# Routing weights of the second routed layer: spread over the partitions by DMA through DRAM instead of by TensorE products

**Trace summary.** The page is one execution under the profiler, slowest core; times in us unless marked ns, Lnnn a source line. Parts: engine busy times, 40 slices in busy tenths (PEclk is TensorE's granted clock), DMA queues, the critical chain, the costliest instruction groups (busy, mean ns, idle before and its releaser), DMA issues. The chain is left out here.

```text
span 1849.2 us, 26237 instructions
## 1 busy us (share of the span) xinstructions
PE 1545.9 (84%) x8357; PEld 1036.8 (56%) x8357; DVE 1263.7 (68%) x2824; ACT 885.1 (48%) x1615; POOL 207.6 (11%) x200
## 2 busy tenths in 40 slices
PE   6999998886999999988678999999999889756005
PEld 5777765554666665656456566566556455422005
DVE  4988965875677675576565666566655568677985
ACT  3666545763655554655423222322322277537752
POOL 3101012120000000214100000000000111010410
PEclk9999999997999999999989999999999999968557
DMA  4000003210000000521000000000000022000001
GB/s 162 1 1 0 1 1 122 51 43 1 1 1 1 0 1 1 186 55 51 14 1 1 1 1 1 1 0 0 1 1 1 13 68 51 24 0 0 0 0 46
DMA packets 23375, 41.73 MB, mean 23 GB/s; under 512 B 7709, under 2 KB 11165, under 8 KB 22238
## 3 DMA queue, kind: packets, MB, share of 16 engines
q1 hardware_dynamic: 23262, 40.32, 7.4%
HBM read 19.32 MB, written 2.10 MB: 12 GB/s over the span
## 5 line engine op out<-in xcount | busy, mean ns | idle before, releaser
L1012 DVE TENSOR_REDUCE mP_a<-psY_a 128x8 f32<-128x512 f32 x192 | 127.8, 687 | 98.2 <-PE psY_a L838 98.1
L1775 ACT ACTIVATE xsh_f<-xs_f 128x512 fp32r<-128x512 f32 x120 | 75.8, 632 | 198.1 <-DVE xs_f L2028 198.0
L756 ACT ACTIVATE probs_a<-psX_a 128x512 f32<-128x512 f32 x192 | 109.0, 595 | 126.2 <-PE psX_a L865 125.4
L2028 DVE TENSOR_TENSOR xs_f<-xT_f,psR_f 128x512 f32<-128x512 f32 x128 | 86.8, 686 | 78.2 <-PE psR_f L1847 75.1
L1891 PE MATMUL psX_f<-xs_f,wo_f2w 128*128 128x512 f32 x256 | 128.6, 594 | 0.0
L2028 DVE TENSOR_TENSOR xs_f<-aoT_f,psR_f 128x512 f32<-128x512 f32 x128 | 85.8, 684 | 61.7 <-PE psR_f L1847 61.5
L1555 DVE SCALAR_TENSOR_TENSOR g_f<-psU_f,cols_f1w,t_f 128x512 f32<-128x512 f32 (+1 forms) x104 | 77.9, 749 | 72.7 <-ACT t_f L1368 70.8
L2423 PE MATMUL ps_f<-wT_f,xq_f 128*128 128x128 f32 x192 | 24.1, 289 | 122.8 <-DVE xq_f L2444 122.8
L1368 ACT ACTIVATE t_f<-psU_f,cols_f1w 128x512 f32<-128x512 f32 (+1 forms) x104 | 71.1, 684 | 76.5 <-PE psU_f L1434 76.3
L1450 PE MATMUL psO_f<-h_f,w_f1w 128*128 128x512 f32 (+1 forms) x208 | 107.6, 599 | 0.0
L865 PE MATMUL psX_a<-xs_a,ks_a 128*128 128x256 f32 x384 | 85.4, 322 | 13.3 <-ACT xs_a L745 13.3
(11 more groups left out here) (450 smaller groups left out, 4088.7 us busy)
## 6 DMA issues: line engine op xcount, KB each, us to landing
xs_a<-qh_a SPq DMA_DIRECT2D x168, 64.0 KB, 2.0
xs_a<-ql_a SPq DMA_DIRECT2D x84, 64.0 KB, 2.0
xs_a<-probs_a SPq DMA_DIRECT2D x36, 64.0 KB, 2.0
x_sb<-in_x SPq DMA_DIRECT2D x1, 2048.0 KB, 7.9
out<-x_sb SPq DMA_DIRECT2D x1, 2048.0 KB, 6.3
w_f1w<-in_F_w SPq DMA_DIRECT2D x2, 792.0 KB
ctxT<-in_ctxT SPq DMA_DIRECT2D x1, 1024.0 KB, 12.2
maskf_a<-in_mask SPq DMA_DIRECT2D x8, 128.0 KB, 2.2
```

The source lines that it names most:

```text
L756: nc.scalar.activation(probs[:, b % 2, g, :, :], psX[g % 2][:].rearrange("p (e t) -> p e t", e=2), ACT.Exp, scale=float(dv) ** -0.5).then_ ...
L1012: nc.vector.tensor_reduce(mP[:, b % 2, h // 2, col:col + 8], psY[h % 2][:].rearrange("p (h k) -> p h k", h=8), axis=AX.X, op=ALU.max).then ...
L1775: nc.scalar.activation(xsh[:, e % RING, :], xs[:, e % RING, :], ACT.Copy).then_inc(s("x_high").sem, 1)
L2028: nc.vector.tensor_tensor(xs[:, e % RING, :], src, psR[e % 2][:], ALU.mult).then_inc(s("scaled").sem, 1)
```

**Old kernel.**

| What | Value |
|---|---|
| median of three runs | 1845.62 us (1844.71 to 1850.81) |
| profiled execution: its own time, its span | 1851.05 us, 1849.2 us |
| busy share of the span: TensorE, VectorE, ScalarE | 84%, 68%, 48% |
| the layer: first spreading product to last output product | 935.7 to 1462.0 us |
| stretch 1193 to 1223 us (q stage): busy TensorE, VectorE, ScalarE | 29.22, 21.15, 8.33 us of 30; granted clock 1.00 |
| stretch 1223 to 1257 us (mostly output stage): the same | 32.42, 20.58, 10.24 us of 34; granted clock 1.00 |
| VectorE, one scaling and one low half | 0.686 and 0.687 us |
| ScalarE, one high half; the copy of the output sums | 0.632 and 0.60 us |
| TensorE idle until a low half was there, whole layer | 4.9 us |
| one output stage: last output product done to first split product of expert 1 | 1252.33 to 1256.45 us |
| DMA share of the 16 engines in the layer | 0.00 |

**Task.**

```python
HID, HD, E, MIN_E = (128, 128, 16, 2)
B, T = (4, 256)
...
rw = _gating(hidden_states, sim_matrix, gates).reshape(b, t, E)
q = jnp.einsum('btc,ech,bte->bth', hidden_states, q_proj, rw)
k = jnp.einsum('btc,ech,bte->bth', hidden_states, k_proj, rw)
v = jnp.einsum('btc,ech,bte->bth', hidden_states, v_proj, rw)
...
attn = jax.nn.softmax(scores, axis=-1)
ao = jnp.einsum('bqk,bkh->bqh', attn, v)
out = jnp.einsum('bth,ehc,bte->btc', ao, o_proj, rw)
```

**Change tried.** The transposed weights stay in f32, 16 rows of 512, and are written to a DRAM buffer, one row of it for each iteration. From there the SyncE queue reads four experts at a time (2,048 numbers, 8 KB) into all 128 partitions, 1 MB a read. The four places of these reads are the raw q, k and v weights, which nothing else needs any longer, and one new buffer; each place is read once for the q stage and once more for the output stage of an iteration. VectorE multiplies by that buffer in SBUF. The spreading products, the cut into three parts, the copy that GpSimd kept for the output stage and the selection matrix are gone. Expert 0 goes through the split products as the others do.

```diff
@@ layer2_ffn
+    routes = nc.dram_tensor("f2_routes", (ITERS, E * T4), F32).ap()
...
+        GROUP = 4
+        spread = [wt[k][:].rearrange("p e d -> p (e d)") for k in ("wq", "wk", "wv", "ring3")]
...
+        def q_use(j):
+            return 0 if isinstance(j, int) and j == 0 else 2 * j - 1
+
+        def o_use(j):
+            return 2 * j - (1 if isinstance(j, int) and j == ITERS else 0)
...
+        @block.sync
+        def _(sp):
+            def write(j):
+                sp.wait_ge(s("gate_parts").sem, s("gate_parts").at(j + 1))
+                sp.dma_start(routes[j].rearrange("(e t) -> e t", e=E), rwT[:, j % 2, :]).then_inc(s("routes_kept").sem, 16)
+
+            def read(j, use, g):
+                sp.wait_ge(s("routes_kept").sem, s("routes_kept").at(16 * (j + 1)))
+                if use:
+                    sp.wait_ge(s("scaled").sem, s("scaled").at(E * (use - 1) + GROUP * (g + 1)))
+                sp.dma_start(spread[g], routes[j, g * GROUP * T4:(g + 1) * GROUP * T4].partition_broadcast(P))\
+                    .then_inc(s(f"spread{g}").sem, 16)
+            groups = range(E // GROUP)
+            write(0)
+            for g in groups:
+                read(0, 0, g)
+            for j in range(ITERS):
+                for g in groups:
+                    if g == 3 and j + 1 < ITERS:
+                        write(j + 1)
+                    if j:
+                        read(j - 1, o_use(j), g)
+                if j + 1 < ITERS:
+                    for g in groups:
+                        read(j + 1, q_use(j + 1), g)
+            for g in groups:
+                read(ITERS - 1, o_use(ITERS), g)
...
@@ ScalarE, main
-                for e in range(1, E):
+                for e in range(E):
                     act.wait_ge(s("scaled").sem, s("scaled").at(qn(j, e + 1)))
...
@@ TensorE
-            def spread(n, e, weights):
-
-                pe.wait_ge(s("scaled").sem, s("scaled").at(n - 1))
-                nc.tensor.matmul(psR[e % 2][:], selb[:, e * P:(e + 1) * P], weights, start=True, stop=True)\
-                    .then_inc(s("gate_bcast").sem, 1)
...
@@ TensorE, main
-                    if e + 2 < E:
-
-                        spread(qn(j, e + 2), e + 2, rwTb[:, q, :])
...
-                    if e == 0:
-                        pe.wait_ge(s("scaled").sem, s("scaled").at(qn(j, 1)))
-                        for n, w32 in enumerate((wq, wk, wv)):
-                            ins = nc.tensor.matmul(psQKV[n][:], w32[:, e, :], xs[:, r, :], start=True, stop=False)
-                    else:
-                        pe.wait_ge(s("x_split").sem, s("x_split").at(split_no(j, e) + 1))
...
+                    pe.wait_ge(s("x_split").sem, s("x_split").at(E * j + e + 1))
+                    for n, (hi_w, lo_w) in enumerate(whl):
+                        for m, (wp, xp) in enumerate(((lo_w, xsh), (hi_w, xsl), (hi_w, xsh))):
...
@@ VectorE
-            def front_parts(steps):
-                three_parts(nc, steps, ex[:], parts[:], hi[:], rest[:], mid[:], E).then_inc(s("gate_ready").sem, 1)
...
-            def scale_by(n, e, src):
-                dve.wait_ge(s("gate_bcast").sem, s("gate_bcast").at(n + 1))
-
+            def scale_by(n, use, e, src):
+                if e % GROUP == 0:
+                    dve.wait_ge(s(f"spread{e // GROUP}").sem, s(f"spread{e // GROUP}").at(16 * (use + 1)))
                 dve.wait_ge(s("hidden").sem, s("hidden").at(n + 1 - RING))
-                nc.vector.tensor_tensor(xs[:, e % RING, :], src, psR[e % 2][:], ALU.mult).then_inc(s("scaled").sem, 1)
+                nc.vector.tensor_tensor(xs[:, e % RING, :], src, spread[e // GROUP][:, e % GROUP * T4:(e % GROUP + 1) * T4], ALU.mult).then_inc(s("scaled").sem, 1)
```

More of the change, by code:

```diff
@@ L96 @@
     "k_proj", "k_high", "kmax", "kmax_ready", "stacked0", "stacked1", "stacked2", "stacked3", "mP_zeroed", "v_zeroed", "v_proj", "k_spread", "k_ready", "max_T", "max_ready",
-    "ones_row", "scores_T", "bv_ready", "bv_proj",
+    "ones_row", "spread0", "spread1", "spread2", "spread3", "scores_T", "bv_ready", "bv_proj",
 ]
@@ L1623, in layer2_ffn_weights @@
     t.update(sim=sb("sim", [P, E]), ones=sb("ones", [P, P]), sg=sb("sg", [P, E]), desc=sb("desc", [P, E]),
-             tri32=sb("tri32", [P, P]), tri=sb("tri", [P, P], BF16), self32=sb("self32", [P, E * P]),
-             selb=sb("selb", [P, E * P], BF16))
+             tri32=sb("tri32", [P, P]), tri=sb("tri", [P, P], BF16), ring3=sb("ring3", [P, E, P]))
     for k in ("wq", "wk", "wv"):
@@ L1629, in layer2_ffn_weights @@
                      (t["desc"][:], dram["desc16"].partition_broadcast(P)), (t["ones"][:], dram["ones"]),
-                     (t["tri32"][:], dram["tri"]), (t["self32"][:], dram["F2_sel"])] +
+                     (t["tri32"][:], dram["tri"])] +
                     [(t[k][:], dram["F2_" + k]) for k in ("wq", "wk", "wv", "wo")],
-                 [(t["selb"][:], t["self32"][:]), (t["tri"][:], t["tri32"][:])],
+                 [(t["tri"][:], t["tri32"][:])],
                  [(t[k][:], t[k + "h"][:], t[k + "l"][:]) for k in ("wq", "wk", "wv")])
@@ L1649, in layer2_ffn @@
         ident = common["ident"]
-        wq, wk, wv, wo, sim, ones, sg, tri, desc, selb = (wt[k] for k in ("wq", "wk", "wv", "wo", "sim", "ones", "sg", "tri",
-                                                                         "desc", "selb"))
+        wo, sim, ones, sg, tri, desc = (wt[k] for k in ("wo", "sim", "ones", "sg", "tri", "desc"))
+        GROUP = 4
+        spread = [wt[k][:].rearrange("p e d -> p (e d)") for k in ("wq", "wk", "wv", "ring3")]
         whl = [(wt[k + "h"], wt[k + "l"]) for k in ("wq", "wk", "wv")]
@@ L1656, in layer2_ffn @@
         sq, ssq, rn = sb("sq", [P, TPI, P]), sb("ssq", [P, TPI]), sb("rn", [P, TPI])
-        lg, ex, gated, oh, oh2, tmp, mask, rest = (sb(n, [P, TPI, E]) for n in ("lg", "ex", "gated", "oh", "oh2", "tmp", "mask", "rest"))
+        lg, ex, gated, oh, oh2, tmp, mask = (sb(n, [P, TPI, E]) for n in ("lg", "ex", "gated", "oh", "oh2", "tmp", "mask"))
         top, gs, inact = sb("top", [P, TPI]), sb("gs", [P, TPI]), sb("inact", [P, TPI])
-        hi, mid = sb("hi", [P, TPI, E], BF16), sb("mid", [P, TPI, E], BF16)
-        parts, rwTb = sb("parts", [P, TPI, P]), sb("rwTb", [P, 2, T4], BF16)
-        rwTo = sb("rwTo", [P, T4], BF16)
+        rwT = sb("rwT", [E, 2, T4])
         RING = 4
@@ L1670, in layer2_ffn @@
         w.update(ln_buffers(sb))
-        psR = [ctx.enter_context(nc.psum_tensor(f"psR{k}_f2", [P, T4], F32)) for k in range(2)]
         psQKV = [ctx.enter_context(nc.psum_tensor(f"psQ{k}_f2", [P, T4], F32)) for k in range(3)]
@@ L1676, in layer2_ffn @@
         psA = psQKV + [psY]
-        NST = LN_STEPS + 1 + 1 + 2 + 5 + 1 + 5 + 1 + 1 + 1 + 1 + 1 + 1 + 1 + 3
+        NST = LN_STEPS + 1 + 1 + 2 + 5 + 1 + 5 + 1 + 1 + 1 + 1 + 1 + 1
         block = ctx.enter_context(nc.Block())
@@ L1688, in on @@
             return 2 * E * j + e - (E if isinstance(j, int) and j == ITERS else 0)
-        def split_no(j, e):
-            return (E - 1) * j + e - 1
+        def q_use(j):
+            return 0 if isinstance(j, int) and j == 0 else 2 * j - 1
+        def o_use(j):
+            return 2 * j - (1 if isinstance(j, int) and j == ITERS else 0)
         def run_mains(eng, main):
@@ L1711, in has_second_next @@
             return not isinstance(j, int) or j + 2 < ITERS
+        @block.sync
[24 more added lines that the diff above has]
+                read(ITERS - 1, o_use(ITERS), g)
         @block.gpsimd
         def _(pool):
-            nc.gpsimd.memset(parts[:], 0.0).then_inc(s("pool_steps").sem, 1)
             pool.wait_ge(s("gate_ready").sem, s("gate_ready").at(1))
@@ L1723, in front @@
                 nc.gpsimd.tensor_tensor(rn[:], ssq[:], common["mhalf"][:, 0:TPI], ALU.pow).then_inc(s("pool_steps").sem, 1)
[L1725 to L1731, removed]
             def main(j, q):
@@ L1735, in main @@
                     front(j + 2)
-                keep_routes(j, q)
             front(0)
@@ L1762, in front_parts @@
                 if not is_first(j, 2):
-                    act.wait_ge(s("routes_kept").sem, s("routes_kept").at(j - 1))
-                nc.scalar.activation(rwTb[:, q, :], psM[:], ACT.Copy).then_inc(s("gate_parts").sem, 1)
+                    act.wait_ge(s("routes_kept").sem, s("routes_kept").at(16 * (j - 1)))
+                nc.scalar.activation(rwT[:, q, :], psM[0:E, :], ACT.Copy).then_inc(s("gate_parts").sem, 1)
             def store_o(j):
@@ L1813, in _ @@
         def _(pe):
-            pe.wait_ge(s("pool_steps").sem, s("pool_steps").at(1))
             pe.wait_ge(s("act_steps").sem, s("act_steps").at(1))
@@ L1833, in front_parts @@
                 for c in range(TPI):
-                    ins = nc.tensor.transpose(psM[:, c * P:(c + 1) * P], parts[:, c, :], ident[:])
+                    ins = nc.tensor.transpose(psM[0:E, c * P:(c + 1) * P], ex[:, c, :], ident[:])
                 ins.then_inc(s("gate_T").sem, 1)
```

(62 more changed lines are left out.)

**Forecast.** The prediction took TensorE to set the layer's pace. Savings of 5.4 us times 8, 43 us, less about 5 us for the first DRAM round trip, made 38 us less: 1808 us, range 1790 to 1836 us.

**After the run.** Run time went down by 1.2%.

| | before | after |
|---|---|---|
| median | 1847.34 us (1844.71 to 1850.81, 4 runs) | 1826.19 us (1821.53 to 1827.8, 4 runs) |
| ratio | 1 | 0.988 (95% interval 0.9853 to 0.9908) |
| span of the profiled execution | 1849.2 us | 1826.0 us |
| the layer: first transposing products to the end of the last output product | 922.97 to 1462.64, 539.7 us | 925.23 to 1438.00, 512.8 us |

The kernel is faster by 21 us, as forecast in direction, but by 56% of the forecast 38 us. In the two profiles the layer itself is 26.9 us shorter; it begins 2.3 us later and what follows it takes 1.4 us longer. Ahead of the layer the change takes away the load of the selection matrix and its copy of 1.91 us on ScalarE; behind it nothing was changed.

The account below looks back on a forecast made before the run.

Parts of the forecast that it names:

- TensorE as the pace: Whole layer: TensorE sets the pace, so 256 spreading products of about 0.225 us, 58 us, leave the pacing engine.
- the two terms per product: Spreading product's cost: q stage 2.33 us an expert with it, 2.09 without; output stage 0.22 us beside 0.86 of work.
- the transfers stay hidden: Weight reads: each 1 MB group takes 4 to 5 us and has some 7 us before the next.
- the strongest rival of the forecast: Reads of one 8 KB row at 10 us each, 80 us an iteration; kernel near 1970 us; chance of slower 0.10.
- the entry of the q stage: Start of each q stage: expert 0's new wait, about 2.1 us, eats what spreads and expert 0 save there.
- chain of output copy, high half and low half: Before expert 0 in each q stage: 0.60, 0.63 and 0.69 us, about 2.1 us with semaphores, formerly hidden.
- The account of one iteration: Saving per iteration: about 2.2 us in the q stage and 3.2 us in the output stage, 5.4 us.
- The first round trip through DRAM: First iteration: a round trip through DRAM before any product costs about 5 us.
- the gate: VectorE's gate steps between experts 6 and 9: 11 us where TensorE needs 8.4 us; 1.1 us more idle than before.

**Why the prediction was right in direction, and where its size came from.**

**Main cause of the measured outcome.** TensorE paces this layer, and 256 spreading products of about 0.22 us left it; this, with all else but expert 0's part, is worth 41.5 us, shown by the kernel with the reads but with expert 0 in full precision as before: 1805.93 us against 1847.47 us. The other part of the change, expert 0 through the split products, gives 20.3 us of that back, to 1826.19 us: at the start of a q stage TensorE now waits 1.93 to 2.83 us for a low half, and at five of six such starts its clock is down when the wait ends.

**Right: TensorE as the pace, and the two terms per product.** The forecast took 2.33 us down to 2.09 us an expert in the q stage, and 3.2 us off an output stage. Measured were 2.10 us, and 3.26 us: from the start of the first product behind the q stage to the end of the output products it was 1229.67 to 1252.49 us (22.82 us) before and is 1220.06 to 1239.62 us (19.56 us) after.

**Right: the transfers stay hidden.** Forecast were 4 to 5 us a read; 4.6 to 4.7 us were measured. VectorE is seen waiting for a read once, 2.6 us, at the start of the layer. With 60 of the 64 reads left out the kernel took 1827.84 us, no less. The Trainium skill, page "SBUF — State Buffer", section "Terms", says that transfers and engines use separate ports of SBUF and cannot conflict there; the kernel without the 60 reads agrees, 1827.84 beside 1826.19 us. So the strongest rival of the forecast, 128 partitions reading one 8 KB row at 10 us a read, did not come about; of the first four reads, issued together, the last landed after 10.9 us, but that happened once.

**Wrong: the entry of the q stage was taken as neutral.** The forecast said that the chain of output copy, high half and low half, about 2.1 us, eats what the spreads and expert 0 save at that place. The chain was sized well (2.01 us), and by idle time alone the place is nearly neutral: the wait grew by 0.70 us (1.31 to 2.01 us), and expert 0 at full clock takes 2.20 us instead of 2.65 us. The step that failed is that an idle TensorE was priced by its idle time alone. In the trace of the changed kernel, five of the six entries that follow an output stage show a granted clock of 0.51 to 0.62 for the 3 us behind the wait; with eight useless products put in the wait, the same 2.01 us later the clock is 1.00 and expert 0 takes 2.20 us instead of 3.75 us. That is 1.55 us five times, 7.8 us, of the 11 us by which the layer's saving in the trace (26.9 us) fell short of 38 us. The Trainium skill, page "TensorE: Matmul & The Clock Gate", section "HAM oscillation — how this bites in real kernels", tells of a kernel in which a wait between bursts of products throws the clock back each time; the trace agrees in kind, with 0.53 granted behind a wait of 2.01 us, though at five entries of six.

**The account of one iteration.** Forecast were 5.4 us saved. From one q stage's first product to the next it was 64.51 us (1189.29 to 1253.80) and is 61.30 us (1180.33 to 1241.63), so 3.21 us were saved: 3.26 us in the output stage and 0.65 us in the q stage (40.38 to 39.73 us), less 0.70 us at the entry (1.31 to 2.01 us). The fall of the clock took 1.55 us; without it the q stage would have given 2.2 us, and the one iteration whose q stage began without a fall did save 4.74 us (64.48 to 59.74 us). The 0.6 us still missing have two parts. At the entry, 0.70 us of wait stand against 0.45 us that expert 0 saves. And experts 1 to 15 gave 1.76 us instead of 2.2 us (37.73 us before, 35.97 us in the kernel with the useless products, at full clock); small waits for low halves are among what is missing there: expert 12 starts 2.39 us after expert 11 where TensorE needs 2.10 us.

**Mis-sized: the ends.** The first round trip through DRAM was put at 5 us; from the layer's first transposing products to the first q product it is 19.82 us (925.23 to 945.05) against 17.22 us (922.97 to 940.19), so 2.6 us. The end was taken for two output stages of 3.2 us each; from the end of the last q stage to the last output product 4.5 us were saved (42.50 to 38.00 us). A sixth fall of the clock took most of the rest: between the two stages TensorE waited 1.54 us for VectorE, and the ten passes behind that wait took 6.23 us. With expert 0 in full precision there is the same wait of 1.54 us, but the clock behind it is 1.00, the ten passes take 4.53 us, and 6.2 us were saved (42.50 to 36.30 us). Timeline of TensorE and the window behind the wait, in the changed kernel and in that one:

```profile
1422.33 6.23 PE L1901 MATMUL psX_f<-xs_f,wo_f2w 128*128 128x512 f32 x10 [1.54 <-DVE xs_f L2025]
1422.33:1425.33 3.00, 3.00 (x4) 1.28 (x5) 2.36 (x4) 0.00 (x0) 0.00 (x0) 0.57 0.00 0
...
1400.70 4.53 PE L1905 MATMUL psX_f<-xs_f,wo_f2w 128*128 128x512 f32 x10 [1.54 <-DVE xs_f L2034]
1400.70:1403.70 3.00, 3.00 (x7) 1.41 (x8) 3.00 (x6) 0.00 (x0) 0.00 (x0) 1.00 0.00 0
```

So six falls, 7.8 and 1.7 us, make 9.5 us of the 11 us. The sixth came in the kernel with the useless products too; why it did not come with expert 0 in full precision stays open.

**Mis-sized: the gate.** Its steps on VectorE were to cost 1.1 us more idle time in an iteration; four experts there take 10.36 us against 10.59 us before, at a need of 8.40 and 9.32 us, so 0.7 us more.

**What to carry to other kernels.**

When work leaves the engine that sets the pace, look at what the removed work was filling: the spreading products stood in the waits between two stages, and without them a wait of 2 us cost itself and, at five places of six, a lower clock after it. Keep a first step that needs no preparation by other engines at the head of each stage, even if it is the dearer one on paper (expert 0 in full precision: 2.82 us from its first product to expert 1's second one, against 2.43 us with split products at full clock, but without the wait). Time each part of a change by itself: here one part was worth 41.5 us and the other cost 20.3 us on top of it. Time it in the kernel where it will run, too: put into the kernel before, without the rest, expert 0's part cost 11.6 us.

**What the runs showed of the hardware that was not expected.**

- The granted clock fell from 1.00 to 0.53 behind a wait of only 2.01 us in a layer where TensorE is otherwise busy nearly all the time. The length of the wait alone doesn't tell whether it falls: a wait of 1.54 us between the two last output stages was followed by 0.57 in the changed kernel and by 1.00 in the kernel with expert 0 in full precision, and in the changed kernel itself a wait of 1.93 us was followed by 1.00, waits of 2.01 us by 0.62 and 0.53.
- Products whose result nobody reads kept the clock up and made the kernel faster: 1812.72 us with them, 1826.19 us without, of which the layer's own trace shows 7.6 us.
- One DRAM row of 8 KB read into all 128 partitions moves up to 424 GB/s beside working engines (the 2.01 us window of the kernel with the useless products), and the scalings that read these places take 0.685 to 0.693 us by the median, the same as the 0.686 us from PSUM before. The Trainium skill, page "SBUF — State Buffer", section "The DMA setup-cost knee (why "@ 1 MiB" ≠ asymptote)", has 1 MiB landing at about 330 to 340 GB/s, which by estimate is 3.1 to 3.2 us; the reads here differ, with 4.6 to 4.7 us measured from issue to landing.
